# An attention and expert kernel: later maxima, earlier send and an early exp at the start of the rounds

## The edit

Group 1 has 2 units of maxima ahead of round 0 in place of 6. Its units in rounds 0, 1 and 2 become 2, 3 and 4, in place of 1, 2 and 2; in all 29 units are made by the end of round 2, as before. In round 2 the units stand ahead of the scores of round 3 on TensorE, not between them. SyncE's wait for the last stores of queries and keys moves behind the first two `max_rows`. ScalarE evaluates one exp ahead of the first `empty_max`.

```diff
-LEAD = 6
+
+EARLY = {-1: 20, 0: 2, 1: 3, 2: 4}
@@ max_slots
-        for k in range(NM + LEAD if rr < 0 else len(TILES[(rr + 1) % NR]) // 2):
+        for k in range(EARLY.get(rr, len(TILES[(rr + 1) % NR]) // 2)):
@@ buffers
+        exp_at_0 = sb("exp_at_0", [P, 1])
@@ SyncE
-            for k in (6, 7):
-                sp.wait_ge(s_sto[k % 4], 16 * N_STORES * (k // 4 + 1))
-
...
             max_rows(0, 0)
             max_rows(0, 1)
+            for k in (6, 7):
+                sp.wait_ge(s_sto[k % 4], 16 * N_STORES * (k // 4 + 1))
             max_rows(1, 0)
@@ ScalarE, projections
             act.wait_ge(s_vone, 1)
+            act.wait_ge(s_z, 5)
             turn(0)
@@ ScalarE, ahead of the rounds
+            act.activation(exp_at_0[:], zero_sb[:, 0:1], ACT.Exp)
             for x in EXTRAS[-1]:
                 empty_max(*x[1:])
@@ TensorE, rounds
                 ahead = len(TILES[(rr + 1) % NR]) if rr + 1 < LAST else 0
+                if rr == max(EARLY):
+                    for n, kind, i, u in mine:
+                        maxima(n, i, u, 1)
+                        maxima(n, i, u, 0)
+                    mine = []
                 for k in range(max(ahead, 2 * len(mine))):
```

## The program it belongs to

```python
def _L0_attn_ref(x, wq, w_down, wk_up, wv_up, wo):
    q = (x @ wq).reshape(B, T, H, D)                 # B, T, H, D = 4, 1024, 16, 8
    lat = x @ w_down
    k = (lat @ wk_up).reshape(B, T, H, D)
    v = (lat @ wv_up).reshape(B, T, H, D)
    q, k = _apply_rope(q, cos, sin), _apply_rope(k, cos, sin)
    scores = jnp.einsum('bqhd,bkhd->bhqk', q, k) * scale
    scores = jnp.where(pages[None, :] <= pages[:, None], scores, jnp.finfo(scores.dtype).min)
    attn = jax.nn.softmax(scores, axis=-1)
    return jnp.einsum('bhqk,bkhd->bqhd', attn, v).reshape(B, T, E) @ wo

x = x + _L0_attn_ref(_layernorm(x), wq, w_down, wk_up, wv_up, wo)
x = x + _L0_ffn_ref(_layernorm(x), ...)              # top 2 of 8 experts, and a shared one
```

## The kernel as it stood

| what | before |
|---|---|
| median of three runs | 891.2 us |
| profiled execution, its span | 892.04 us, 890.2 us |
| TensorE matmul busy | 735.9 us, 83% |
| VectorE busy | 569.9 us, 64% |
| ScalarE busy | 506.8 us, 57% |
| GpSimd busy | 254.3 us, 29% |
| chain that ended last | PE 61%, DVE 17%, ACT 10%, DMA 4%, SPq 4%, issue 3% |

### Profiler output for the unedited kernel

One profiled execution on the slowest core, in us unless ns is written; L12 is line 12 of the kernel. 1 busy time (PEld: TensorE's weight loads), 2 busy tenths in 40 slices (PEclk: granted clock), 3 DMA queues, 4 the chain that ended last, 5 costly groups with the idle time before them and its releaser, 6 DMA issues.

```text
span 890.2 us, 15454 instructions
## 1 busy us (share of the span) xinstructions
PE 735.9 (83%) x5063; PEld 355.2 (40%) x5063; DVE 569.9 (64%) x961; ACT 506.8 (57%) x1064; POOL 254.3 (29%) x395
## 2 busy tenths in 40 slices
PE   1884499999878998889987888589899999999970
PEld 0441022223233232332232322365566666666650
DVE  5588789998878988688977770262344444444434
ACT  3573178878876878767878678521233333333320
POOL 2585010111113611117111062124033333334330
PEclk9997599999999999999999999888999999999995
DMA  6135102222012211112111013012011111111109
GB/s 191 41 131 182 45 2 63 64 62 60 25 45 72 68 57 45 55 28 82 41 38 41 2 38 108 1 31 57 10 42 42 41 43 43 42 43 42 39 13 282
DMA packets 55737, 52.51 MB, mean 59 GB/s; under 512 B 8477, under 2 KB 47704, under 8 KB 55660
## 3 DMA queue, kind: packets, MB, share of 16 engines
q1 hardware_dynamic: 50460, 41.78, 16.4%
q0 software_dynamic: 4320, 8.47, 2.9%
q10 hardware_dynamic: 880, 1.28, 0.4%
HBM read 33.26 MB, written 18.75 MB: 58 GB/s over the span
## 4 chain that ended last, share of the span: by engine, by line
PE 61%; DVE 17%; ACT 10%; DMA 4%; SPq 4%; issue 3%; POOL 0%; ACTq 0%; DVEq 0%; POOLq 0%
PE ps L1262 12%; DVE mx L942 12%; PE ps L1325 7%; PE ps L1339 7%; PE ps L1340 7%; PE ps L1248 7%; ACT arena L731 5%; PE ps L1144 4%; PE ps L1317 3%; PE ps L1222 3%; SPq L469 2%; PE ps L1156 2%; DMA k_scr<-arena 2%; PE ps L1231 1%; SPq L557 1%
## 5 line engine op out<-in xcount | busy, mean ns | idle before, releaser
L942 DVE TENSOR_REDUCE mx<-ps 128x2 f32<-128x1024 f32 (+3 forms) x352 | 341.9, 1024 | 52.3 <-PE ps L1144 51.7
L731 ACT ACTIVATE arena<-ps 128x512 f32<-128x512 f32 x576 | 299.6, 604 | 39.2 <-PE ps L1248 36.5
L1248 PE MATMUL ps<-arena 51*128 51x512 bf16 (+4 forms) x768 | 183.5, 335 | 33.1 <-ACT arena L731 25.6
L1144 PE MATMUL ps<-arena 48*128 48x512 bf16 (+4 forms) x768 | 174.1, 349 | 37.9 <-DVE mx L942 32.7
L1262 PE MATMUL ps<-arena,v_all 128*9 128x512 f32 (+3 forms) x1536 | 157.8, 499 | 9.8 <-ACT arena L731 9.7
L655 POOL DMA_INDIRECT y_scr<-v_all,idx_u x71 | 69.7, 981 | 162.5 <-ACT v_all L831 156.2
L1248 PEld LDWEIGHTS ps<-arena 63*128 63x128 bf16 (+1 forms) x768 | 53.3, 95 | 153.2 <-ACT arena L731 102.3
L1075 DVE TENSOR_TENSOR v_all<-v_all,ps 128x512 f32<-128x512 f32 x71 | 48.9, 689 | 81.2 <-PE ps L1340 81.2
L600 POOL CAST m_part<-m_neg 16x128 bf16<-16x128 f32 x32 | 9.0, 282 | 306.0 <-ACT m_neg L746 306.0
L838 ACT ACTIVATE v_all<-ps 128x512 f32<-128x512 f32 x71 | 42.4, 597 | 67.2 <-PE ps L1339 67.2
L1070 DVE COPY v_all<-ps 128x512 f32<-128x512 f32 x71 | 49.1, 691 | 48.3 <-PE ps L1317 48.3
(11 more groups left out here) (157 smaller groups left out, 761.8 us busy)
## 6 DMA issues: line engine op xcount, KB each, us to landing
v_all<-x_scr SPq DMA_DIRECT2D x71, 65.0 KB, 1.8
arena<-y_scr SPq DMA_DIRECT2D x16, 256.0 KB, 5.2
q_scr<-arena SPq DMA_DIRECT2D x8, 384.0 KB, 3.1
k_scr<-arena SPq DMA_DIRECT2D x8, 384.0 KB, 4.3
arena<-q_scr SPq DMA_DIRECT2D x32, 96.0 KB
arena<-k_scr SPq DMA_DIRECT2D x32, 96.0 KB
x_all<-in_L_attn_x_dram SPq DMA_DIRECT2D x4, 512.0 KB, 7.5
arena<-q_scr SPq DMA_DIRECT2D x32, 64.0 KB
```

The source lines that it names most:

```text
L731: act.activation(prob[:, rr % 3, j:j + len(prs), 0:w], ps[4 + n % 3][:, 0:len(prs) * w].rearrange("p (j t) -> p j t", t=w), ACT.Exp, scale ...
L942: ins = dve.tensor_reduce(dst[:, :, r:r + n_r, qt % TC], two[:, :, at:at + n_r * w].rearrange("p h (a w) -> p h a w", w=w), AX.X, ALU.max)
L1144: ins = pe.matmul(banks[:, 2 * (n % 2) + h, at:at + w], q_op[i % 3][HALF_ROWS * h:HALF_ROWS * h + rows, r, qt * P:qt * P + P], k_op[i % 3] ...
L1248: ins = pe.matmul(ps[4 + n % 3][:, a * w + at:a * w + at + sw], k_op[i % 3][HALF_ROWS * h:HALF_ROWS * h + rows, pr, kt * P:kt * P + P], q_ ...
```

## Forecast, written ahead of the run

One chain, from the first minus-maxima sent to the first exp, was taken to decide the start of the attention rounds. Moved work +4.6, table load -1.3, idle filled -2.9, new gaps +2.0 gave +2.4 us: 893.6 us, range 889.0 to 896.0.

## On the chip

The edit cost 0.88% of the run time.

The changed kernel took 898.18 us (median of 8 runs, 896.2 to 901.93) against 890.99 us for the kernel before in the same sessions: ratio 1.0088, 95% interval 1.0062 to 1.0113. One of the 8 runs of the kernel before took 3738.24 us; it is left out of the ratio, which is not the quotient of the two medians (that is 1.0081). The change is slower by some 7 us, outside the predicted range of 889.0 to 896.0 us.

What follows compares the result with a forecast made beforehand.

Steps and rivals of the forecast that it cites:

- The table load: Start of the attention rounds: the early exp takes ScalarE's table load of 1.28 us off the chain to the first exp.
- The moved wait: Before the first scores: sending the maxima ahead of the stores' wait brings nothing; the first scores stay at 107.00.
- The moved units: Group 1, rounds 0 to 2: nine units, not five, so 4.6 us of VectorE's work moves behind the first scores.
- 2.9 filled: VectorE's idle time of 1.89 us ahead of 114.42 and 1.04 ahead of 120.09 takes up moved work: -2.9 us.
- 2.0 of new gaps: VectorE, rounds 0 to 2: new gaps between units because TensorE adds values between the rounds: +2.0 us.
- The held scores: Round 2, units ahead of scores: ScalarE idles, TensorE goes at VectorE's pace, its lag may reach 3.5 us.
- The clock: Strongest way to a faster kernel: clock rises earlier with TensorE busier from 108, unit gaps close, 888.4 us; no separate chance.
- Nothing given back: Behind round 2: the two orders are the same and both engines nearly full, so little comes back.
- The sum's 2.4 us: Start of the attention rounds, total slowdown: +4.6 (moved) -1.3 (table) -2.9 (idle filled) +2.0 (new gaps) = +2.4 us.

## Afterwards

### Why the prediction was wrong

**The outcome.** The change made the kernel slower by a ratio of 1.0088 (1.0062 to 1.0113), 898.18 against 890.99 us. A small slowdown was forecast, 893.6 us with a range up to 896.0; direction and place were right, though a slowdown had a chance of 0.44 against 0.43 for no change beyond 0.3%; the size was a third of what was measured.

**The main cause, shown.** A unit is one set of score products on TensorE and their reduction to maxima on VectorE. Four units of the second group, which used to be made ahead of the first scores, are made behind them in the changed kernel, and the four units of round 2 stand ahead of round 3's scores. These later maxima are the whole loss: with them alone put back, and the early exp and the moved wait kept, the kernel took 890.47 us (ratio 0.9989, 0.997 to 1.0007). Measured from the first scores to the second output copy (ScalarE copies the attention output of the first group's second half of queries out of PSUM), the trace had 27.41 us with them put back and 35.35 us in the changed kernel, 7.94 us more. The split of these, each from one trace:

| | first scores to second output copy, us |
|---|---|
| before | 29.11 |
| changed | 35.35 |
| maxima put back | 27.41 |
| round 2's units between the scores again | 33.02 |
| products made three times, clock up | 33.20 |
| both of these | 31.92 |

- 4.51 us (31.92 - 27.41) are the four units, and whatever the added products cost. The units ran before while the maxima rows were in flight, and now they run on VectorE behind the first scores. They are paid at nearly their full price of 4 x 1.16 = 4.6 us.
- 3.43 us (35.35 - 31.92) come from holding round 3's scores behind four reductions and from the clock. They overlap: putting the order right and keeping the clock up saved 2.33 and 2.15 us alone, 3.43 together. The order put right also raised the mean clock from 118 to 128 us, from 0.50 to 0.66.

The intervals of the three last kernels' ratios (1.0059, 1.0055 and 1.0032) overlap, and those of the first two overlap the changed kernel's as well, so this split rests on the traces. They show 5.60 us of lag, and the medians are 7.2 us apart; where the rest arises stays open. That the low clock is no accident of one execution is borne out by the mean granted clock over all timed runs: 0.936 in the changed kernel, 0.942 with the maxima put back, 0.943 with the products made three times. It was 0.939 with round 2's units between the scores, 0.941 with both, and 0.940 to 0.941 in the kernel before, run beside these experiments. Ten microseconds at half speed in 895 make 0.006.

**The table load (right).** The prediction took 1.28 us off for the exp made early. From the first scores to the first reduction it was 111.31 - 107.00 = 4.31 us before and 109.39 - 106.36 = 3.03 us after: 1.28. The Trainium skill's page "ScalarE: Activation LUTs", section "What ACT_TABLE_LOAD costs", gives about 1283 ns for the load and about 1380 ns more for a drain. The trace has the load; of a drain this path shows nothing, since the gain is 1.28 and not 2.66, and here the measurement decides. In whole runs the gain does not stand clear of the noise: with the maxima put back and the early exp kept, the ratio of 0.9989 has an interval of 0.997 to 1.0007.

**The moved wait (right).** It was said to bring nothing, as the wait had ended when the queue had issued its last load. The transfer's duration did not change (6.10 and 6.19 us), and the send lay between 97.46 and 98.58 us in the five kernels that have the wait moved, against 98.20 in the one before.

**The moved units (right in size, wrong in what they would fill).** The prediction charged 4.6 us for four units moved behind the first scores, and then took 2.9 us off because VectorE had been idle that long there. To the first reduction behind round 2, before: 4.31 us until VectorE starts, 5.85 busy, 2.93 idle, 13.09 in all. After: 3.03, then 10.50 busy and 4.5 idle, 18.03 in all. The busy time grew by 4.65 as forecast. The idle time did not shrink by 0.9 (2.9 filled, 2.0 of new gaps), it grew by 1.6: the first gap did close, from 1.89 to 0.24 us, but the one behind round 2 opened from 1.04 to 4.25. This is the step that failed, 2.5 us of the sum. Even with the scores no longer held and the clock up, VectorE idled 0.57 + 0.21 + 1.49 = 2.27 us of that time, hardly less than the 2.51 us (1.46 + 1.05) with the units put back. That idle time was not free room. The traces suggest why: VectorE's gaps end with TensorE's next products, and before these TensorE adds the values (1.89 us from 120.18) and its scores wait for ScalarE (0.26 and 0.70 us), so units added to a round move the wait instead of filling it. No run tests this reason by itself.

**The held scores (seen, priced too low).** The prediction said that ScalarE idles and TensorE goes at VectorE's pace in round 2. It does: four units of 0.39 us of products with 0.74 us of waiting between them, while ScalarE sits idle for 5.13 us. But it had given this no time beyond the 2.0 us of gaps; in the changed kernel VectorE then waited 4.25 us for TensorE's next unit, against 1.04 before. With the order put right, and the clock low for a shorter time, that wait was 2.33 us.

**The clock (wrong direction).** The clock stood in the prediction only as the way to a faster kernel, by rising earlier, and the 888.4 us given for it lay below the forecast's own range. It did rise earlier, at 111.2 against 114.8 us, but so it did with the maxima put back (at 111.4), so the moved units were not needed for that. In the changed kernel it then fell: TensorE, paced by VectorE, was busy 2.83 of the 6 us from 112 to 118 (4.86 with the maxima put back), and was granted 0.50 from 118 to 128. With TensorE kept busy by repeated products, 4.87 of the 6 us, it did not fall again, and the stretch took 2.15 us less. The Trainium skill, "TensorE: Matmul & The Clock Gate", section "HAM oscillation — how this bites in real kernels", tells of gaps between bursts of matmuls that bring the clock back down. Here no gap from 112 us on was over 0.74 us, and the clock fell all the same. The sum had no term for a low clock. From the first reduction behind round 2 to the second output copy the changed kernel took 17.32 us (124.39 to 141.71) and the one before 16.02 (120.09 to 136.11), 1.3 us more. With the 4.94 us up to that reduction this is 6.24 us from the first scores on; in this trace the first scores came 0.64 us earlier, and 5.60 us of lag are left. The sum's 2.4 us, the 2.5 of the idle time and the 1.3 of the slower stretch together make the 6.2.

**Nothing given back (right).** The prediction said that little would come back behind round 2. From the second to the seventeenth output copy the lag was 5.59 to 5.61 us.

### What to carry to other kernels

Work that ran in the shadow of a transfer was free here. Moved behind it, into a loop in which three engines wait for each other, it cost nearly its full time on VectorE (4.51 us for 4.6), although that engine's timeline showed 2.9 us of idle time there. So ask what ends each gap, and whether that waits in turn for the work that is to fill it. Before holding one engine's work behind another's pace, look at how busy TensorE will be in that stretch, since work that was not touched pays for a low clock afterwards. Where a change has several parts, a kernel that takes one of them back and keeps the others shows which part costs the time.

### What the runs showed of the hardware

- The granted clock fell to 0.50 at 118 us although TensorE was never idle for longer than 0.74 us in the 6 us before; it was busy 2.83 us of them. With 4.87 (products made three times) and 4.86 (maxima put back) of the 6 it stayed at 1.00. With 4.23 (units between the scores again) it fell at about 119.5 us, later and for a shorter time.
- Making the same products three times, 24 matmuls more, did not lengthen the path: in the traces the stretch went from 35.35 to 33.20 us. The medians, 898.18 and 896.66 us, point the same way, but the intervals of the ratios overlap.
- An exp evaluated early moved the 1.28 us of the table load off the path, and ScalarE's two copies in between, at 83.72 and 98.85 us, brought no further load before the exp at 107.08.
